# Softmax attention: the first turn's queries are rotated by VectorE, copies go ahead of squares, and the output weights are split inside the turn

## The diff under test

VectorE gets the rotation of the first turn's two query tiles, which GpSimd did. ScalarE copies the keys and each query tile out of PSUM ahead of that tile's squares, and the next inputs change order (`xn` before `ctx`, on ScalarE and GpSimd). VectorE's low half of `xn` for turn 1 moves behind the key and query splits, and the split of the first `wo` moves from ahead of turn 0 to its inside, where later groups' first turns ("start") have it.

```diff
@@ ScalarE, ahead of the turns
-                for tt in range(TB):
-                    square_q(0, tt)
-                ctx_hi(1)
-                xn_hi(1)
                 keysT_hi(0)
                 for tt in range(TB):
                     qT_hi(tt, 0)
+                    square_q(0, tt)
+                xn_hi(1)
+                ctx_hi(1)
                 weights_hi("wo", 1)
@@ GpSimd, ahead of the turns
-                q_rotate(0, 0)
-                q_rotate(0, 1)
                 q_norm(0, 0)
                 q_norm(0, 1)
+                xn_lo(1)
                 ctx_lo(1)
-                xn_lo(1)
@@ VectorE
+                def first_q_rotate(tt):
+
+                    dve.wait_ge(done["q_raw"], tt + 1)
+                    if tt:
+                        dve.wait_ge(done["q"], tt)
+                    rows = q_raw[:, tt, :].rearrange("p (h e) -> p h e", h=HG)
+                    cos_w, sin_w = (w[:, tt:tt + 1, :].broadcast_to([P, HG, HD1]) for w in (q_cos, q_sin))
+                    rotate(q_a[:, :, :], q_b, rows, cos_w, sin_w).then_inc(lk["qb"], 1)
+                    dve.wait_ge(lk["qb"], tt + 1)
+                    dve.tensor_tensor(q_rows[:, tt, :], q_a[:, :, :].rearrange("p a b -> p (a b)"), q_b[:, :, :].rearrange("p a b -> p (a b)"),
+                                      ALU.add).then_inc(done["q"], 1)
@@ VectorE, ahead of the turns
                 b_moments(NT - 1)
-                xn_lo(1)
+                for tt in range(TB):
+                    first_q_rotate(tt)
                 keysT_lo(0)
                 qT_lo(0, 0)
                 qT_lo(1, 0)
-                weight_lo("wo", 4)
+                xn_lo(1)
@@ VectorE, in a turn
-                    if pos == "start":
+                    if pos in ("first", "start"):
                         weight_lo("wo", 4 * g + 4)
```

More of the change, by code:

```diff
@@ L2131, in q_rotate @@
                     k = 2 * m + tt + 1
-                    first = isinstance(m, int) and m == 0
                     pool.wait_ge(done["q_raw"], k)
-                    if not first or tt:
-                        pool.wait_ge(done["q"], k - 1)
+                    pool.wait_ge(done["q"], k - 1)
                     rows = q_raw[:, tt, :].rearrange("p (h e) -> p h e", h=HG)
@@ L2141, in q_rotate @@
                     pool.wait_ge(lk["qb"], k)
-                    if not first:
-                        pool.wait_ge(full["qT"], k - 2)
+                    pool.wait_ge(full["qT"], k - 2)
                     pool.tensor_tensor(q_rows[:, tt, :], q_a[:, :, :].rearrange("p a b -> p (a b)"), q_b[:, :, :].rearrange("p a b -> p (a b)"),
```

## The computation

```python
q = rms_norm((x @ wq).reshape(B, L, 16, 128), q_norm_w)
k = rms_norm((x @ wk).reshape(B, L, 4, 128), k_norm_w)
k_ctx = rms_norm(h_ctx_kv @ wk_ctx, k_norm_w)
q = q * cos + rotate_half(q) * sin
k = k * cos + rotate_half(k) * sin
k_full, v_full = concat([k_ctx, k]), concat([v_ctx, v])   # repeated for 4 query heads each
probs = softmax(q @ k_full.T / sqrt(128) + causal_mask)
out = (probs @ v_full) @ wo
```

## The kernel as it stood

| what | before |
|---|---|
| median of 3 runs | 1722.27 us (1722.12 to 1725.61) |
| the profiled execution's own time | 1723.24 us |
| its span | 1721.4 us |
| TensorE (PE) busy | 1633.1 us, 95% |
| VectorE (DVE) busy | 1256.4 us, 73% |
| ScalarE (ACT) busy | 1041.6 us, 61% |
| GpSimd (POOL) busy | 795.3 us, 46% |
| PE busy, 500 to 520 us / 520 to 540 us | 15.24 / 15.66 of 20 us |
| PE busy, 540 to 560 us / 560 to 580 us | 18.85 / 20.00 of 20 us |

### Its profile

The page is one execution under the profiler, slowest core; times in us unless marked ns, Lnnn a source line. Parts: engine busy times, 40 slices in busy tenths (PEclk is TensorE's granted clock), DMA queues, the critical chain, the costliest instruction groups (busy, mean ns, idle before and its releaser), DMA issues.

```text
span 1721.4 us, 28191 instructions
## 1 busy us (share of the span) xinstructions
PE 1633.1 (95%) x9397; PEld 1317.1 (77%) x9428; DVE 1256.4 (73%) x2762; ACT 1041.6 (61%) x2079; POOL 795.3 (46%) x886
## 2 busy tenths in 40 slices
PE   7999999889888999999999999999999999889997
PEld 7999989644456988888888888888888888754443
DVE  4334566578766877888878778778788787769996
ACT  4654455377756665666656656656666565546764
POOL 1111111244467364564554645635546455337775
PEclk9999999999999999999999999999999999989999
DMA  8655565668753212115121123131223311245553
GB/s 296 272 232 209 209 274 237 244 164 205 190 146 130 85 50 87 60 50 171 50 85 62 49 89 134 50 98 49 63 85 123 94 54 49 104 138 126 122 126 95
DMA packets 168646, 222.05 MB, mean 129 GB/s; under 512 B 82896, under 2 KB 116688, under 8 KB 164176
## 3 DMA queue, kind: packets, MB, share of 16 engines
q1 hardware_dynamic: 168528, 220.58, 39.7%
HBM read 157.23 MB, written 44.96 MB: 117 GB/s over the span
## 4 chain that ended last, share of the span: by engine, by line
PE 52%; DVE 10%; POOL 6%; issue 6%; DMA 2%; ACT 2%; SPq 2%; POOLq 0%; DVEq 0%; ACTq 0%
PE c_A L65 17%; PE c_D L65 9%; PE c_C L65 5%; PE c_B L65 5%; PE c_B L1850 3%; PE c_C L1850 3%; POOL d_h L1301 2%; PE c_C L1841 2%; PE c_D L1841 2%; DVE d_up L1414 2%; PE c_A L1841 2%; PE c_B L1841 2%; DVE d_gate L1410 1%; DMA b_xqT<-b_xq 1%; DVE d_h_max L1430 1%
## 5 line engine op out<-in xcount | busy, mean ns | idle before, releaser
L2017 ACT ACTIVATE c_probs<-c_probs,c_n_bias,c_q_scale 128x384 f32<-128x384 f32 (+1 forms) x256 | 192.5, 753 | 172.8 <-DVE c_n_bias L2285 171.1
L2156 POOL TENSOR_TENSOR c_k_sse<-c_k_ss,c_consts 128x2 f32<-128x2 f32 x64 | 12.6, 197 | 438.7 <-DVE c_k_ss L2240 438.6
L2296 DVE TENSOR_SCALAR c_probs<-c_probs,c_p_inv 128x384 f32<-128x384 f32 (+1 forms) x256 | 104.6, 451 | 4.6
L65 PE MATMUL c_D<-c_wq_hi,c_xnT_hi 128*128 128x512 f32 x256 | 105.6, 413 | 0.0
L65 PE MATMUL c_D<-c_wq_hi,c_xnT_lo 128*128 128x512 f32 x256 | 100.4, 392 | 0.0
L65 PE MATMUL c_D<-c_wq_lo,c_xnT_hi 128*128 128x512 f32 x256 | 99.8, 390 | 0.0
L2236 DVE TENSOR_TENSOR c_oT_lo<-c_A,c_oT_hi 128x512 fp32r<-128x512 f32 x64 | 44.2, 691 | 73.6 <-ACT c_oT_hi L2031 73.5
L65 PE MATMUL c_A<-c_probsT_hi,c_v_hi 128*128 128x512 f32 x224 | 89.5, 399 | 0.0
L65 PE MATMUL c_A<-c_probsT_lo,c_v_hi 128*128 128x512 f32 x224 | 89.0, 397 | 0.0
L65 PE MATMUL c_A<-c_probsT_hi,c_v_lo 128*128 128x512 f32 x224 | 88.9, 397 | 0.0
L2144 POOL TENSOR_TENSOR c_q_rows<-c_q_a,c_q_b 128x512 f32<-128x512 f32 x64 | 83.4, 1304 | 6.9 <-POOL c_q_b L2140 3.8
(11 more groups left out here) (305 smaller groups left out, 5652.8 us busy)
## 6 DMA issues: line engine op xcount, KB each, us to landing
a_ffn_raw<-in_ffn_w SPq DMA_DIRECT2D x8, 3072.0 KB, 17.2
a_ffn_raw<-in_ffn_w SPq DMA_DIRECT2D x8, 2496.0 KB, 10.2
c_raw_xn<-xnT SPq DMA_DIRECT2D x64, 256.0 KB, 3.4
c_raw_ctx<-in_ctxT SPq DMA_DIRECT2D x32, 512.0 KB, 4.9
c_x_res<-xw SPq DMA_DIRECT2D x32, 512.0 KB, 3.7
xw<-c_y SPq DMA_DIRECT2D x32, 512.0 KB, 3.2
ffn_ternary<-a_ffn_out SPq DMA_DIRECT2D x4, 1536.0 KB, 15.3
ffn_ternary<-a_ffn_out SPq DMA_DIRECT2D x4, 1248.0 KB, 8.0
```

Of the source, the lines that this page charges most:

```text
L65: mm = pe.matmul(out, a, b, start=(k == 0), stop=(k == n - 1))
L2017: ins = act.activation(probs[:, u, j, 0:kb * P], probs[:, u, j, 0:kb * P], ACT.Exp, bias=n_bias[:, u, j:j + 1], scale=q_scale[:, u // 2, h ...
L2296: ins = dve.tensor_scalar(row, row, p_inv[:, u, j:j + 1], None, ALU.mult)
```

## A guess before measuring

TensorE was taken to pace the softmax turns, except at their start, where the first softmax waits for GpSimd and VectorE. The sum was 5.4 - 0.9 - 0.5 = 4.0 us gained, giving 1718.2 us, range 1716.2 to 1720.7.

## On the chip

Change in run time: -0.22%.

| | before | after |
|---|---|---|
| median, 20 executions each | 1724.83 us (1722.12 to 1728.80) | 1721.20 us (1716.12 to 1725.65) |
| ratio, after to before | | 0.9978, 95% interval 0.9971 to 0.9985 |
| span of the profiled execution | 1721.4 us | 1715.0 us |

The kernel is faster by 0.22%, 3.8 us by the ratio (2.6 to 5.0 by its interval). The two profiled spans differ by 6.4 us, and that is not the change: they have to be cut first. One mark lies in both ahead of the first altered instruction, and is called Y here: the start of VectorE's sum for the last FFN row (511.48 us before, 505.97 after). What comes ahead of Y is the same program in both, and differed by 5.51 us. Behind Y, two more marks tell what the change did: the first exponential of turn 0, and the first score matmul of turn 1.

A forecast was written before the change was run, and what follows sets the result against it.

The forecast's parts named there:

- The level it started from: Starting time of the kernel before: 1722.27 us, median of three executions, from which 4.0 us were taken to forecast 1718.2 us.
- 5.44 us at most, from two idle times of ScalarE: Ahead of ScalarE's first exponential: waits of 2.10 us for the second query tile and 3.34 us for the bias can go.
- 0.9 us back, for the two engines side by side and new short waits: Ahead of turn 0: VectorE's rotation and GpSimd's last FFN operations slow each other; with short transpose waits, 0.9 us lost.
- 0.5 us back, for the split inside the turn: Inside the first turn: VectorE has little room for the output-weight split while GpSimd rotates the next queries; 0.5 us lost.
- Later turns keep the gain: After the first turn: TensorE sets the pace of later turns, so they keep the gain of 4.0 us.
- The strongest way to slower: First turn: split delays output halves and query rows by 3.41 us, slowed GpSimd delays first softmax; about 1724.5 us; slower 0.05.

## Review

### Why the prediction was right in its direction and missed in its number

The main cause, with times counted from a mark ahead of the change: in the kernel before, VectorE split the output weights (3.41 us) right ahead of its first row maximum, and the first exponential waited 3.34 us for the bias that follows from it. The move of that split into the turn is what made the kernel faster. With this move alone the first exponential came 3.29 us sooner and turn 1 began 2.58 us sooner, and the whole time fell by 1.9 us (0.2 to 3.4); with the rotation on VectorE and the new orders but without this move they came 0.57 and 0.58 us sooner, and no change of the whole time shows (ratio 0.9997, 0.9985 to 1.0008).

Point by point:

- **The level it started from.** This step failed, and it is what put the measured time outside the range. The prediction took 4.0 us off 1722.27 us, the median of three executions, and gave a range of 1716.2 to 1720.7 us. Over twenty executions the kernel before has a median of 1724.83 us, 2.56 us higher, and over another 35 one of 1723.5 us. The measured 1721.20 us lies 0.5 us above the range; taken off 1724.83 us, the same 4.0 us would have given 1720.8. The range spoke of the change and left out how executions differ: those of the kernel after lie between 1716.12 and 1725.65 us. In six profiled executions the work ahead of the change, the same in all, reached one mark between 505.97 and 517.66 us.
- **5.44 us at most, from two idle times of ScalarE.** The first of them stood ahead of the transposed second query tile (2.10 us), the second ahead of the softmax bias (3.34 us). Right as a bound. Both idle times are gone, and VectorE had the room for the rotation, which took it 4.24 us. The two are not worth the same, though: the move of the split removed the wait of 3.34 us and gained nearly all of it, while the rotation and the new orders removed the one of 2.10 us and gained little without the move of the split, as ScalarE then waited 3.48 us for the bias.
- **0.9 us back, for the two engines side by side and new short waits.** Right in kind, and the size lies between the two measured ones: in the two traces of the changed kernel 1.73 and 0.59 us came back (5.44 less the 3.71 and 4.85 us that were gained at the first exponential). In both, GpSimd's three small operations took 1.85 or 1.86 us instead of 1.01 beside the rotation, and ScalarE's normalisation that waits for them started 0.84 us later behind the mark. Page "SBUF — State Buffer" of the Trainium skill, section "SBUF: two separate sides", has a VectorE operation with two SBUF inputs and a GpSimd operation that reads SBUF shut each other out for a whole instruction; the trace agrees as far as it goes, with 0.69 us for an operation that took 0.27 alone, and with each of the three ending 0.05 to 0.14 us behind a VectorE operation beside it in the first trace. The two traces differ in TensorE's clock during the transposes ahead of turn 0, 0.50 in one and 1.00 in the other: ScalarE waited 1.74 us for these transposes in one and 0.80 us in the other, 0.94 of the 1.14 us between the two.
- **0.5 us back, for the split inside the turn.** Not seen, so this term was too high. VectorE still waited 0.20 us for ScalarE behind the split, and TensorE waited for no rotated query in that turn.
- **Left out of the sum: TensorE's clock.** This step failed too: the lower clock was put at nothing, and cost 1.62 us. With the start of the turn earlier, TensorE came to the transposes of the probabilities 2.2 us ahead of their operand. In the kernel before that wait was 1.15 us and the granted clock stayed at 1.00; here it fell to 0.50, the level of 1.2 GHz, and the 20 matmuls behind the first eight took 1.62 us longer, in both traces. The transposes behind the wait started 11.27 us behind the first exponential before and 11.26 and 11.28 after, so the loss lies behind them. With nine matmuls in place of the wait the clock stayed at 1.00, the level of 2.4 GHz, in one trace, and these 1.6 us were gone; the matmuls themselves took back some 0.7 us of it. A clock of 0.50 stood in the kernel before too, but ahead of turn 0, beside waits of 2.08 and 3.86 us for the rotated queries; in turn 0 it came with the change. The Trainium skill, page "TensorE: Matmul & The Clock Gate", section "HAM oscillation — how this bites in real kernels", describes the like for waits on DMA: a wait lets the clock fall, and the next piece of work starts slow. The trace agrees for a wait on VectorE, of 2.2 us, which is shorter than those waits.
- **Later turns keep the gain.** Not contradicted, and not resolved: from turn 1's first score to the end it was 1162.51 us before, and 1163.88 and 1161.84 us in the two traces after.
- **The strongest way to slower**, a split that delays output halves and query rows and a slowed GpSimd that delays the first softmax by more than it gains, did not come about: the first exponential came 3.71 and 4.85 us sooner. Its time of about 1724.5 us was not worked out from the 3.41 us of the split that it names.

So the sum by the traces is 5.44 - 1.73 - 1.45 = 2.26 us in one execution and 5.44 - 0.59 - 1.48 = 3.37 us in the other, where the last term is the 1.62 us of the lower clock, less some 0.2 us by which the 21 matmuls behind it had been longer in the kernel before (5.07 us; 4.89 and 4.90 after). The whole times gave 3.8 us (2.6 to 5.0) in one comparison, and 2.2 us (0.7 to 4.0) in the second. The distance between the first medians, 3.63 us, lies close to the 4.0 forecast, and that is in part luck: the sum held 0.5 us that did not show and left out 1.62 us that did, and by the traces it comes to less than 4.0 both times. What stays open is whether the rotation and the orders add anything to the move of the split: the traces put turn 1's start from 0.3 us later to 0.8 us sooner than with that move alone, and the intervals of the times overlap. No run parts the rotation from the orders.

### What to carry to other kernels

A wait that the profile names is worth what the next wait leaves of it: without the move of the split, 6.0 us of TensorE's waits for rotated queries went away and came back as 5.2 us for the first row maximum. Look for a long operation in program order ahead of the first link of a chain, even where the chain of waits doesn't name it, and move it to where later rounds already have it. For a change of a few microseconds in a kernel whose executions differ by as many, cut the traces at a mark ahead of the change, and take the starting level from many executions.

### What the runs showed of the hardware that was not expected

- In turn 0, a wait of 2.2 us on TensorE, behind a stretch at a granted clock of 1.00, was followed by a stretch at 0.50 in both traces of the changed kernel; a wait of 1.15 us in the same place of the kernel before was not. The length of one wait alone does not settle it: ahead of turn 0, waits of 2.50 to 2.64 us at one place (for the last normalised FFN row) were followed by 0.50 in three of four traces with the rotation on VectorE, and by 1.00 in the fourth, with 2.50 us.
- GpSimd's work on 128x1 operands was stretched by VectorE's 128x512 operations beside it from 0.19 to 0.55 and from 0.27 to 0.69 us, and in turn 0 its 128x4 power, 1.34 us before, took 2.94 us beside the moved split.
- The same program reached one mark ahead of the change between 505.97 and 517.66 us in six executions. What moved it stays open; from 300 to 350 us TensorE's granted clock lay between 0.83 and 0.97 in them.
